# First mixture of a four-layer tower: the shared expert's first group between the router's groups, the expert choice in its second group, and the next layer's weights fetched a stage early

## The chip, the cores and the metric

The kernel is one program on one core of a Trainium2 chip. The metric is the device time of one execution in microseconds (us); the number given for a kernel is the median of its runs.

## What is computed

The reference takes 2048 token numbers, looks up rows of 512 and passes them through four blocks, each with a residual: attention with a feed-forward part, a first mixture of experts, a second attention, a second mixture. The change lies in the first mixture (`xt` is the normalised 2048 x 512 input) and in how the second attention gets its weights:

```python
scores = softmax(xt @ Wg.T)                        # 16 experts in 4 sets
gidx = top_k(scores.reshape(T, 4, 4).max(-1), 2)   # the best 2 sets
topi = top_k(masked, 4)                            # the best 4 experts of those sets
weights = take_along_axis(scores, topi)
h = silu(xt @ W1[e].T) * (xt @ W3[e].T)            # 16 experts of 352
y = sum over chosen e of weights * (h @ W2[e].T)
z = silu(xt @ Ws1.T) * (xt @ Ws3.T) @ Ws2.T        # the shared expert of 704, for every token
out = y + z
```

## The kernel before, in words

The program runs its stages one after the other with a barrier between them. Each engine (PE for matmuls, DVE and ACT for elementwise work, POOL for some elementwise work and for indirect transfers, SP for plain transfers) runs its own list in order, and semaphores tie the lists together. Tokens are handled in four groups of 512, each of four tiles of 128. A product of full precision is made of three passes: every operand is cut into a part (fp32r, ACT's cast) and a rest (operand minus part), and part x part, part x rest and rest x part are added up in PSUM.

`mixture_first_route` is the stage that the change rewrites. Its work, in the order of before:

- For each group: DVE normalises it into the one buffer `a` (`norm_vector`, L95 to L110: statistics, POOL's reciprocal root at L140, then the apply at L107); SP stores `a` to memory (L1559); PE turns it by 16 transposes into `ps_a` (L1745); ACT copies that to `aT` (L1707); PE makes the router's 16 scores (L1751) and turns them back (L1757), with an ACT copy after each (L1710, L1712). `a` may be overwritten when the group is turned and stored.
- Among this, the shared expert's weights come in as six pieces through two buffers `m_raw` (loads L1550, four pieces of up weights with 128x1408, two of down weights with 128x1536). ACT casts a piece (L1720), POOL makes its rest (L1572), and a buffer is loaded again when its rest is made. In POOL's list group g's reciprocal root stands behind the rests of group g-1's pieces.
- When all four groups are scored and all six rests made (waits on `aT_ready`, `r_out`, `cut_rest` ahead of `shared(0, False)`), PE begins the shared expert: for each group six up products (`ps_a`, 24 matmuls each, L1771; two buffers, so product m waits for the hidden rest of product m-2), then four down products (`ps_d`, 18 matmuls each, L1781). Behind each up product ACT does silu (L1725), DVE the gate (L1598), ACT the cast (L1728) and DVE the hidden rest (L1601); behind each down product DVE adds into `h` (L1610).
- DVE's list in group 0 also holds the choice of experts (L1618 to L1666), `routing_vector`, and `routing_slots` (L1021 to L1060: where each token's rows go), which stands ahead of the gate of group 0's last product. When the slots are known, POOL sends 64 indirect transfers (L1120), waits for them, and reads the map back (L1123). After group 3, DVE and PE turn the map into lists (L1684 to L1692) and the stage ends.

`experts` is the next stage: 47 blocks, with SP loading two weight tensors per block (L1189, L1192). `attention_second` is the stage after: SP first loads the four tiles of expert results of group 0 (`combine_load`, L1447) with the loads of four bf16 weights (L1851) between the second and the third tile, then four bias rows (L1855). DVE adds a tile's four results into `h` (L1460) as tiles come in, then normalises the group; ACT casts the weights (L1964) after all eight loads.

Of the kernel before, what the change touches and what calls it, by code (L numbers as in the profile page):

```python
# [1125 lines left out]
def experts(k, d, r, mid, gated):  # L1126
# [53 lines left out]
    with k.nc.Block() as block:  # L1180
        @block.sync
        def _(sp):
# [290 lines left out]
def mixture_first_route(k, d):  # L1473
# [64 lines left out]
    def groups(engine, group):  # L1538

        with engine.Fori(1, GROUPS - 1) as g:  # L1540
            group(g, False)
        group(GROUPS - 1, True)

    with k.nc.Block() as block:
        @block.sync
        def _(sp):
            def load(s):
                if s >= 2:
                    sp.wait_ge(cut_rest, s - 1)
                sp.dma_start(piece(s)[0], d["ws_up"][s, :, :] if s < 4 else d["ws_down"][s - 4, :, :])\  # L1550
                    .then_inc(raw_in[s % 2], 16)

            sp.sem_inc(rows_out, FIRST)
# [3 lines left out]
            for g in range(GROUPS):  # L1557
                sp.wait_ge(a_ready, g + 1)
                sp.dma_start(r.rows[g * GN:(g + 1) * GN, :].rearrange("(j p) n -> p j n", p=P), a[:, :, :])\  # L1559
                    .then_inc(rows_out, 16)  # L1560
                load(2 + g)
            sp.wait_ge(rows_out, FIRST + 16 * GROUPS)

        @block.gpsimd
        def _(pool):
            for g in range(GROUPS):
                if g > 0:
                    norm_gpsimd(pool, k, norm, g - 1)
                for s in pieces_of(g):
                    came, part, rest = piece(s)  # L1570
                    pool.wait_ge(cut, s + 1)
                    pool.tensor_tensor(rest, came, part, ALU.subtract).then_inc(cut_rest, 1)  # L1572
            routing_constants(pool, r, w)
            routing_scatter(pool, r, w)

        @block.vector
        def _(v):
            v.sem_inc(hid_rest, FIRST)
            v.sem_inc(added, FIRST)
            steps = Steps(v, dve)  # L1580
            v.sem_inc(a_ready, 1)
            with steps.loop(GROUPS - 1, 2 * GT) as i:
                wait_alone(v, t_ready, FIRST + (i + 1) * KC, norm.passed)
                wait_alone(v, rows_out, FIRST + 16 * (i + 1), norm.passed)
                norm_vector(v, steps, norm, i, lambda j: tile_of(h, i + 1, j), lambda j: a[:, j, :])\
                    .then_inc(a_ready, 1)
            def rest_of_rows(g):
                for half in range(2):
                    two = slice(2 * half, 2 * half + 2)
                    v.wait_ge(rows_cut, 2 * g + (half + 1))  # L1590
                    v.tensor_tensor(rowsT[1][:, two, :], aT[:, two, bass.ds(g * GN, GN)], rowsT[0][:, two, :],
# [12 lines left out]
            def shared_down(g, last):  # L1604
                if not last:
                    rest_of_rows(g + 1)
                for j in range(GT):
                    v.wait_ge(down_mm, g * GT + (j + 1))
                    t = tile_of(h, g, j)
                    v.tensor_tensor(t, ps_d[j % 2][:, :], t, ALU.add).then_inc(added, 1)  # L1610


            rest_of_rows(0)
            v.wait_ge(r_out, FIRST + GROUPS)
            v.wait_ge(rows_out, FIRST + 16 * GROUPS)
            v.wait_ge(cut_rest, PIECES)

# [3 lines left out]
                            ALU.subtract).then_inc(top_ready, 1)  # L1621
            v.wait_ge(exp_ready, 1)
# [10 lines left out]
                                       AX.X, ALU.max))  # L1633
            steps.settle()
            for t in range(TILES):
                steps.note(v.max(set_best[:, t, :], sets[:, t, :]))
            shared_up(0, 0)
            steps.settle()
            for t in range(TILES):
                steps.note(v.max_index(set_index[:, t, :], set_best[:, t, :], sets[:, t, :]))  # L1640
            v.wait_ge(w.made, routing_made(w))
# [3 lines left out]
            for c, o in ((0, open0), (1, open1)):  # L1645
                steps.note(v.tensor_tensor(o[:, :, :], set_indexf[:, :, c:c + 1].to_broadcast([P, TILES, SETS0]),
                                           w.iota_e[:, :, 0:SETS0].to_broadcast([P, TILES, SETS0]), ALU.is_equal))
            steps.settle()
# [5 lines left out]
            shared_up(0, 1)  # L1654
# [7 lines left out]
            for t in range(TILES):  # L1662
                steps.note(v.max(r.best[:, t, :], allowed[:, t, :]))
            steps.settle()
            for t in range(TILES):
                steps.note(v.max_index(w.index[:, t, :], r.best[:, t, :], allowed[:, t, :]))  # L1666
            shared_up(0, 2)
            steps.settle()
            routing_vector(v, steps, r, w)
            shared_up(0, 3)  # L1670
            shared_up(0, 4)
# [4 lines left out]
            def shared_vector(g, last):  # L1676
                for m in range(nm):
                    shared_up(g, m)
                shared_down(g, last)

            groups(v, shared_vector)
# [13 lines left out]
        def _(act):  # L1695
            act.sem_inc(aT_ready, FIRST)
            act.sem_inc(r_out, FIRST)

            def cut_rows(g):
                for half in range(2):  # L1700
                    two = slice(2 * half, 2 * half + 2)
                    act.copy(rowsT[0][:, two, :], aT[:, two, bass.ds(g * GN, GN)]).then_inc(rows_cut, 1)

            for g in range(GROUPS):
                for half in range(2):
                    act.wait_ge(t_ready, FIRST + g * KC + (2 * half + 2))
                    act.copy(aT[:, 2 * half:2 * half + 2, g * GN:(g + 1) * GN], ps_a[half][:, :, :])\  # L1707
                        .then_inc(aT_ready, 1)
# [886 lines left out]
```

## Time and profile before

| | us |
|---|---|
| median of 3 runs (2310.04 to 2312.78) | 2312.19 |
| the profiled execution | 2309.41 |
| its span, first to last instruction | 2307.6 |
| PE busy | 1961.9 (85%) |
| DVE busy | 1313.3 (57%) |
| ACT busy | 884.6 (38%) |
| POOL busy | 542.7 (24%) |

The profile is of one execution. Times in its rows run from the span's start. Busy shares are averages over stages with quite different limits, so a stage is read by itself. The stage `mixture_first_route` runs from about 826.5 to 1127, `experts` to about 1801, `attention_second` from there. A row of the order of time gives the start, the duration, the engine, the line, the operation with its tiles, and in brackets how long the engine stood idle before it and what ended that.

### The profile page before, as it was taken

How to read it: one execution, taken by the hardware profiler on the slowest of the kernel's cores; microseconds unless marked ns; L12 is line 12 of the kernel's file. 1: busy time of each engine (PE TensorE's matmuls, PEld its weight loads, DVE VectorE, ACT ScalarE, POOL GpSimd, SP SyncE). 2: the span in 40 equal slices, each digit the busy share in tenths (PEclk: the TensorE clock that was granted, in tenths of full speed). 3: DMA queues.
4: the chain of work that ended last, by engine and by line, in shares of the span. 5: the costliest groups of instructions: out<-in, count | busy, mean ns of one | idle time of the engine just before them, and what ended most of it. 6: DMA issues, size and time to landing. Idle time of an engine off the chain costs nothing. (4 is left out here: it accounts for less than half of the span.)

```text
span 2307.6 us, 31705 instructions
## 1 busy us (share of the span) xinstructions
PE 1961.9 (85%) x10735; PEld 1620.2 (70%) x10735; DVE 1313.3 (57%) x2356; ACT 884.6 (38%) x1715; POOL 542.7 (24%) x572
## 2 busy tenths in 40 slices
PE   3989989579999956899699999999999298865991
PEld 2666666468888834677599999999999177734881
DVE  5767566554434433422267766676666578574555
ACT  2544345332222222111156555555555233241331
POOL 4310100240000022470133344333432000002552
PEclk9898898789999988899899999999999599976996
DMA  4200000100100021000366666666673520063446
GB/s 124 74 0 0 0 0 1 60 18 19 37 18 0 0 87 65 1 1 1 140 218 241 229 245 243 248 227 239 246 250 136 196 108 38 0 219 115 137 138 241
DMA packets 62751, 251.59 MB, mean 109 GB/s; under 512 B 12480, under 2 KB 15936, under 8 KB 53344
## 3 DMA queue, kind: packets, MB, share of 16 engines
q1 hardware_dynamic: 36736, 172.52, 21.4%
q0 software_dynamic: 25952, 78.27, 9.5%
q8 instruction: 35, 0.57, 0.1%
q14 instruction: 28, 0.23, 0.0%
HBM read 203.22 MB, written 47.53 MB: 109 GB/s over the span
## 5 line engine op out<-in xcount | busy, mean ns | idle before, releaser
L1400 PE MATMUL m0e_ps_u<-m0e_rowsT,m0e_up_part 128*128 128x256 f32 (+1 forms) x1128 | 318.7, 283 | 5.5 <-DVE m0e_rowsT_rest L1336 5.5
L1400 PE MATMUL m0e_ps_u<-m0e_rowsT,m0e_up_part_rest 128*128 128x256 f32 (+1 forms) x1128 | 318.9, 283 | 0.0
L1400 PE MATMUL m0e_ps_u<-m0e_rowsT_rest,m0e_up_part 128*128 128x256 f32 (+1 forms) x1128 | 317.5, 281 | 0.0
L1400 PEld LDWEIGHTS m0e_ps_u<-m0e_rowsT,m0e_up_part 128*128 128x128 f32 (+1 forms) x1128 | 204.7, 181 | 8.0 <-issue 5.9
L1400 PEld LDWEIGHTS m0e_ps_u<-m0e_rowsT_rest,m0e_up_part 128*128 128x128 f32 (+1 forms) x1128 | 204.8, 182 | 2.2
L1400 PEld LDWEIGHTS m0e_ps_u<-m0e_rowsT,m0e_up_part_rest 128*128 128x128 f32 (+1 forms) x1128 | 204.7, 181 | 0.0
L1330 DVE TENSOR_TENSOR m0e_up_part_rest<-x,m0e_up_part 128x704 fp32r<-128x704 f32 x188 | 166.9, 889 | 46.9 <-ACT m0e_up_part L1276 46.1
L1245 POOL DMA_INDIRECT m_result<-m0e_y,m0e_put x94 | 97.1, 1032 | 247.9 <-DVE m0e_y L1367 233.6
L1276 ACT CAST m0e_up_part<-x 128x704 fp32r<-128x704 f32 x188 | 146.0, 778 | 16.4 <-DMA m0e_down<-in_m_down 16.4
L718 DVE TENSOR_TENSOR h<-ps_p,h 128x512 f32<-128x512 f32 x128 | 88.5, 691 | 105.7 <-PE ps_p L829 103.7
L140 POOL TENSOR_TENSOR norm_rstd<-norm_var_eps,minus_half 128x4 f32<-128x4 f32 x21 | 21.3, 1016 | 514.8 <-DVE norm_var_eps L104 448.6
L1342 DVE TENSOR_TENSOR m0e_hid<-m0e_act_up,m0e_ps_u 128x256 f32<-128x256 f32 x141 | 59.3, 420 | 138.9 <-ACT m0e_act_up L1287 138.9
L1287 ACT ACTIVATE m0e_act_up<-m0e_ps_u 128x256 f32<-128x256 f32 x141 | 53.9, 382 | 211.6 <-PE m0e_ps_u L1400 211.4
L780 ACT ACTIVATE ps_f<-ps_f,ff_bias 128x512 f32<-128x512 f32 x64 | 42.4, 662 | 239.3 <-PE ps_f L816 239.2
L1235 POOL DMA_INDIRECT m0e_xrows<-m_rows,m0e_pick x94 | 118.1, 1256 | 54.3 <-POOL m0e_pick L1232 38.2
L1418 PE MATMUL m0e_ps_d<-m0e_down_part,m0e_hidT 128*128 128x512 f32 (+1 forms) x282 | 115.7, 410 | 0.4 <-DVE m0e_hidT_rest L1348 0.4
L816 PE MATMUL ps_f<-ff_aT,ff_part 128*128 128x512 f32 x256 | 102.7, 401 | 13.1 <-DVE ff_aT_rest L699 8.2
L1418 PE MATMUL m0e_ps_d<-m0e_down_part_rest,m0e_hidT 128*128 128x512 f32 (+1 forms) x282 | 111.8, 396 | 0.0
L1418 PE MATMUL m0e_ps_d<-m0e_down_part,m0e_hidT_rest 128*128 128x512 f32 (+1 forms) x282 | 111.2, 394 | 0.0
L816 PE MATMUL ps_f<-ff_aT,ff_part_rest 128*128 128x512 f32 x256 | 101.8, 398 | 0.0
L816 PE MATMUL ps_f<-ff_aT_rest,ff_part 128*128 128x512 f32 x256 | 101.7, 397 | 0.0
L829 PE MATMUL ps_p<-ff_part,gT 128*128 128x512 f32 x256 | 101.2, 395 | 0.0
(365 smaller groups left out, 4938.9 us busy)
## 6 DMA issues: line engine op xcount, KB each, us to landing
x<-in_m_up SPq DMA_DIRECT2D x47, 1408.0 KB, 6.3
m0e_down<-in_m_down SPq DMA_DIRECT2D x47, 768.0 KB, 9.0
x<-m_result SPq DMA_DIRECT2D x16, 1024.0 KB, 8.0
ff_raw<-in_ff SPq DMA_DIRECT2D x8, 1024.0 KB, 4.8
m_rows<-a SPq DMA_DIRECT2D x8, 1024.0 KB, 6.0
m_y<-m_result SPq DMA_DIRECT2D x16, 512.0 KB, 10.1
m_raw<-in_m_up SPq DMA_DIRECT2D x8, 512.0 KB, 5.0
m_raw<-in_m_down SPq DMA_DIRECT2D x8, 512.0 KB, 5.2
```

The costliest lines, as they stand in the source:

```text
L718: v.tensor_tensor(t, ps_p[j % 2][:, :], t, ALU.add).then_inc(h_done, 1)
L780: act.activation(f, f, ACT.Gelu_apprx_tanh, bias=bias[m // GROUPS % 2][:, c:c + 1])\
L816: mm = pe.matmul(ps_f[m % 2][c][:, :], fc_weights(q, w, a_, c), aT[t][:, a_, g * GN:(g + 1) * GN], start=(a_ == 0 and p == 0), stop=(a_ == ...
L829: mm = pe.matmul(ps_p[j % 2][:, :], gT[m % 2][t][:, c, j * P:(j + 1) * P], proj_weights(q, w, c), start=(c == 0 and p == 0), stop=(c == SC ...
L1235: pool.indirect_dma_start(rows[q][:, j, :], None, r.rows, bass.IndirectOffsetOnAxis(ap=pick[q][:, j:j + 1].bitcast(U32), axis=0)).then_inc ...
L1245: pool.indirect_dma_start(r.result, bass.IndirectOffsetOnAxis(ap=put[q][:, j:j + 1].bitcast(U32), axis=0), y[q][:, j, :], None).then_inc(y ...
L1276: act.copy(part, came).then_inc(cut[q], 1)
L1287: act.activation(act_up[0:size, m, :], ps_u[m][0:size, 0, :], ACT.Silu).then_inc(act_done, 1)
L1330: v.tensor_tensor(rest, came, part, ALU.subtract).then_inc(cut_rest[q], 1)
L1342: v.tensor_tensor(hid[0:size, m, :], act_up[0:size, m, :], ps_u[m][0:size, 1, :], ALU.mult)\
L1400: mm = pe.matmul(ps_u[m][0:size, side, :], up_parts[q][w][:, a, first:first + size], rowsT[x][:, a, :], start=(a == 0 and p == 0), stop=(a ...
L1418: mm = pe.matmul(ps_d[j][:, :], hidT[x][0:size, m, j * P:(j + 1) * P], down_parts[q][w][0:size, m, :], start=(m == 0 and p == 0), stop=(m ...
```

## The change

The same arithmetic is done; only the order and the engine of some of it change.

- Shared expert: the weight pieces are loaded and cut first. PE begins group 0's up products when group 0 and group 1 are turned and the four up pieces are cut; the turning, router product and score turning of groups 1 to 3 stand between group 0's products. Transposes now go through the two `ps_d` buffers, one chunk (512 columns) at a time, with one ACT copy per chunk.
- The six weight rests move from POOL to DVE. DVE normalises groups 1 to 3 in two pieces (statistics early, apply later).
- The expert choice now runs while PE is in group 0's down products and group 1's up products; `routing_slots` stands behind group 1's down products. So POOL's 64 indirect transfers start after it.
- The loops over groups become straight lists.
- `experts` gets a `fetch`: after its third weight load SP issues the four loads of the second attention's bf16 weights, into a tile that now exists through both stages; `attention_second` loads the four result tiles in one go, and ACT casts the weights without waiting for its biases.

```diff
-def experts(k, d, r, mid, gated):
+def experts(k, d, r, mid, gated, fetch=None):
...
             load(1, 0)
+            if fetch is not None:
+                fetch(sp)
             with sp.Fori(0, turns - 1) as i:
...
             load(0)
             load(1)
-            for g in range(GROUPS):
-                sp.wait_ge(a_ready, g + 1)
-                sp.dma_start(r.rows[g * GN:(g + 1) * GN, :].rearrange("(j p) n -> p j n", p=P), a[:, :, :])\
-                    .then_inc(rows_out, 16)
-                load(2 + g)
-            sp.wait_ge(rows_out, FIRST + 16 * GROUPS)
+            store(0)
+            load(2)
+            load(3)
+            store(1)
+            load(4)
+            load(5)
+            store(2)
+            store(3)
...
         def _(pool):
-            for g in range(GROUPS):
-                if g > 0:
-                    norm_gpsimd(pool, k, norm, g - 1)
-                for s in pieces_of(g):
-                    came, part, rest = piece(s)
-                    pool.wait_ge(cut, s + 1)
-                    pool.tensor_tensor(rest, came, part, ALU.subtract).then_inc(cut_rest, 1)
+            norm_gpsimd(pool, k, norm, 0)
             routing_constants(pool, r, w)
+            for g in range(2, GROUPS):
+                norm_gpsimd(pool, k, norm, g - 1)
             routing_scatter(pool, r, w)
...
+            statistics(1)
+            rest_of_weights(0, 1)
             rest_of_rows(0)
-            v.wait_ge(r_out, FIRST + GROUPS)
-            v.wait_ge(rows_out, FIRST + 16 * GROUPS)
-            v.wait_ge(cut_rest, PIECES)
+            apply(1)
+            rest_of_weights(2, 3)
+            statistics(2)
+            rest_of_weights(4, 5)
+            shared_up(0, 0)
+            apply(2)
+            shared_up(0, 1)
+            statistics(3)
+            shared_up(0, 2)
+            apply(3)
+            shared_up(0, 3)
+            shared_up(0, 4)
+            shared_up(0, 5)
+            rest_of_rows(1)
...
+            rest_of_rows(2)
+            for j in range(GT):
+                shared_add(1, j)
             routing_slots(v, steps, r, w, ps_r[:, 0:TILES * E0], ps_q[:, 0:TILES * E0])
-            shared_up(0, 5)
-            shared_down(0, False)
...
+            turn_out(0)
+            cut_rows(0)
+            cut_weights(0)
+            router_out(0)
+            cut_weights(1)
+            scores_out(0)
+            turn_out(1)
+            cut_weights(2, 3, 4, 5)
+            act.wait_ge(cut_rest, PIECES)
+            shared_up(0, 0)
+            router_out(1)
+            shared_up(0, 1)
+            scores_out(1)
+            turn_out(2)
...
+            turn(0)
+            router(0)
+            turn_scores(0)
+            turn(1)
+            pe.wait_ge(rows_rest, 2)
+            pe.wait_ge(cut_rest, UPS)
+            up(0, 0)
+            router(1)
+            up(0, 1)
+            turn_scores(1)
+            turn(2)
+            up(0, 2)
+            router(2)
+            up(0, 3)
+            turn_scores(2)
+            turn(3)
+            up(0, 4)
+            router(3)
+            up(0, 5)
+            turn_scores(3)
             pe.wait_ge(cut_rest, PIECES)
-            shared(0, False)
-            groups(pe, shared)
+            pe.wait_ge(aT_ready, GROUPS * KC)
+            down(0)
...
 def mixture_first_experts(k, d):
-    experts(k, d, k.route0, MID0, True)
+    def fetch(sp):
+        for n in "qkvo":
+            sp.dma_start(k.raw2[n][:, :, :], row_chunks(d["w2" + n])).then_inc(k.raw2_in, 16)
+
+    experts(k, d, k.route0, MID0, True, fetch)
...
-            combine_load(sp, cb, 0, (0, 1))
-            for n in "qkvo":
-                sp.dma_start(raw[n][:, :, :], row_chunks(d["w2" + n])).then_inc(weights_in, 16)
-            combine_load(sp, cb, 0, (2, 3))
+            combine_load(sp, cb, 0)
...
-            act.wait_ge(weights_in, WEIGHTS)
+            act.wait_ge(k.raw2_in, 16 * 4)
```

Two places in DVE's list and one in SP's show the move. First DVE around `routing_slots` before (L1021 is its first instruction, L1060 its last; L1598 and L1601 are the gate and the hidden rest of an up product, L1591 the rest of the next group's rows, L1610 the adds behind the down products):

```order
L1598 TENSOR_TENSOR m_ps_a<-m_raw,m_ps_a 128x512
L1601 TENSOR_TENSOR m_hidT_rest<-m_ps_a,m_hidT 128x512
L1021 MEMSET a 128x16
...
L1060 CAST m_slot<-m_slotf 128x64
L1598 TENSOR_TENSOR m_ps_a<-m_raw,m_ps_a 64x512
L1601 TENSOR_TENSOR m_hidT_rest<-m_ps_a,m_hidT 64x512
L1591 TENSOR_TENSOR m_rowsT_rest<-x,m_rowsT 128x1024 x2
L1610 TENSOR_TENSOR h<-m_ps_d,h 128x512 x4
```

And the same place in the change, which is now in the list behind group 1's last product (L1607, L1610, L1600 and L1616 are the gate, the hidden rest, the rows' rest and the adds):

```order
L1607 TENSOR_TENSOR m_ps_a<-m_raw,m_ps_a 64x512
L1610 TENSOR_TENSOR m_hidT_rest<-m_ps_a,m_hidT 64x512
L1600 TENSOR_TENSOR m_rowsT_rest<-x,m_rowsT 128x1024 x2
L1616 TENSOR_TENSOR h<-m_ps_d,h 128x512 x4
L1021 MEMSET a 128x16
...
L1060 CAST m_slot<-m_slotf 128x64
L1607 TENSOR_TENSOR m_ps_a<-m_raw,m_ps_a 128x512
L1610 TENSOR_TENSOR m_hidT_rest<-m_ps_a,m_hidT 128x512
```

The slots stood ahead of one gate of group 0; they now stand ahead of all gates of group 2 and behind all adds of group 1.

ACT's list at the start of the stage in the change (L1725 copies a turned chunk, L1731 casts group 0's rows, L1746 casts a weight piece, L1735 and L1739 copy scores, L1751 is the first silu with its table):

```order
L1725 COPY x<-m_ps_d 128x512 x4
L1731 CAST m_rowsT<-x 128x1024 x2
L1746 CAST m_ups<-m_raw 128x1408
L1735 COPY m_scoresT<-m_ps_r 16x512
L1746 CAST m_ups<-m_raw 128x1408
L1739 COPY m_scores<-m_ps_q 128x64
L1725 COPY x<-m_ps_d 128x512 x4
L1746 CAST m_ups<-m_raw 128x1408 x2
L1746 CAST m_downs<-m_raw 128x1536 x2
L1751 ACT_TABLE_LOAD
L1751 ACTIVATE m_raw<-m_ps_a 128x512
```

All weight casts now stand behind two groups' copies; before, the last two stood behind four.

SP's list, the transfers from the experts' third load to the second attention's first tiles, as a difference:

```order
 L1192 DMA m0e_down<-in_m_down 128x1536
...
+L1883 DMA raw_q<-in_w2q 128x4x512
+L1883 DMA raw_k<-in_w2k 128x4x512
+L1883 DMA raw_v<-in_w2v 128x4x512
+L1883 DMA raw_o<-in_w2o 128x4x512
...
-L1447 DMA x<-m_result 128x2048 x2
-L1851 DMA raw_q<-in_w2q 128x4x512
...
-L1447 DMA x<-m_result 128x2048 x2
...
+L1449 DMA x<-m_result 128x2048 x4
```

The four weight loads go from between the result tiles to the start of the experts' stage.

## Rows read from the trace of the kernel before

**Rows 1.** Busy time of each engine in one stretch, the stage's start.
```profile
core 0: us, PE busy (x) PEld busy (x) DVE busy (x) ACT busy (x) POOL busy (x), PEclk, DMA share, GB/s
826.40:902.40 76.00, 29.82 (x112) 15.41 (x112) 17.93 (x42) 22.11 (x25) 22.43 (x11) 0.74 0.35 114
```

**Rows 2.** Order of time, PE: turnings, router products, first shared product, ranks.
```profile
826.96 1.96 PE L1745 MATMUL m_ps_a<-ident,a 128*128 128x128 f32 x16 [2.11 <-DVEq L1581]
...
844.88 3.67 PE L1745 MATMUL m_ps_a<-ident,a 128*128 128x128 f32 x16 [9.83 <-DVE a L107]
849.74 5.19 PE L1751 MATMUL m_ps_r<-x,wg 128*16 x8 [1.19 <-ACT x L1707]
...
871.68 3.60 PE L1751 MATMUL m_ps_r<-x,wg 128*16 x8 [1.19 <-ACT x L1707]
...
902.47 0.77 PE L1771 MATMUL m_ps_a<-m_rowsT,m_ups 128*128 128x512 f32 x1 [8.71 <-POOL m_downs_rest L1572]
...
932.87 0.59 PE L1012 MATMUL m_ps_r<-a,m_before_p 128*128 128x256 f32 x2
```

**Rows 3.** Order of time, POOL, DVE and ACT at the stage's start, and landing of the first two loads.
```profile
857.82 6.26 POOL L1572 TENSOR_TENSOR m_ups_rest<-m_raw,m_ups 128x1408 fp32r<-128x1408 f32 x2 [15.03 <-ACT m_ups L1720]
...
842.83 1.91 DVE L107 TENSOR_SCALAR a<-h,norm_mean_var,norm_rstd 128x512 f32 x4 [1.12 <-POOL norm_rstd L140]
...
884.15 2.36 DVE L1591 TENSOR_TENSOR m_rowsT_rest<-x,m_rowsT 128x1024 fp32r<-128x1024 f32 x2
...
837.09 1.36 ACT L1720 CAST m_ups<-m_raw 128x1408 fp32r<-128x1408 f32 x1
...
m_raw<-in_ws_up SPq DMA_DIRECT2D x2, 704.0 KB, 6.3
```

**Rows 4.** The page's groups: a weight rest on DVE in the experts.
```profile
L1330 DVE TENSOR_TENSOR m0e_up_part_rest<-x,m0e_up_part 128x704 fp32r<-128x704 f32 x188 | 166.9, 889 | 46.9 <-ACT m0e_up_part L1276 46.1
```

**Rows 5.** Order of time, ACT: silu of group 0's first two products, groups 2's and 3's first.
```profile
910.67 0.60 ACT L1725 ACTIVATE m_raw<-m_ps_a 128x512 f32<-128x512 f32 x1 [5.64 <-PE m_ps_a L1771]
...
916.27 0.60 ACT L1725 ACTIVATE m_raw<-m_ps_a 128x512 f32<-128x512 f32 x1 [3.65 <-PE m_ps_a L1771]
...
1027.07 0.60 ACT L1725 ACTIVATE m_raw<-m_ps_a 128x512 f32<-128x512 f32 x1 [19.93 <-PE m_ps_a L1771]
...
1078.82 0.60 ACT L1725 ACTIVATE m_raw<-m_ps_a 128x512 f32<-128x512 f32 x1 [19.94 <-PE m_ps_a L1771]
```

**Rows 6.** Order of time, DVE: first and last instruction of routing_slots; PE behind it.
```profile
935.69 0.07 DVE L1021 MEMSET a<- 128x16 f32 x1
...
949.51 0.20 DVE L1060 CAST m_slot<-m_slotf 128x64 int32<-128x64 f32 x1
...
951.68 0.79 PE L1781 MATMUL m_ps_d<-m_downs,m_hidT 64*128 64x512 f32 x1 [8.74 <-DVE m_hidT_rest L1601]
```

**Rows 7.** Order of time, POOL: the 64 transfers and the map; the map's landing; DVE's end.
```profile
950.55 1.05 POOL L1120 DMA_INDIRECT m_map<-m_row_back,m_slot  x1 [46.01 <-DVE m_slot L1060]
...
953.17 1.96 POOL L1120 DMA_INDIRECT m_map<-m_row_back,m_slot  x1 [0.30 <-issue]
...
1037.72 0.57 POOL L1123 DMA_DIRECT2D m_map_sb<-m_map  x1 [4.05 <-DMA m_map<-m_row_back,m_slot]
...
DMA to landing us min/median/max: 2.1/2.1/2.1
...
1124.76 0.69 DVE L1610 TENSOR_TENSOR h<-m_ps_d,h 128x512 f32<-128x512 f32 x1 [3.84 <-PE m_ps_d L1781]
```

**Rows 8.** Order of time, DVE at the third tile in the second attention.
```profile
1817.50 6.80 DVE L1460 SCALAR_TENSOR_TENSOR h<-x,m_weight_group,h 128x512 f32<-128x512 f32 x8 [4.17 <-DMA x<-m_result]
```

**Rows 9.** Busy time in one stretch early in the experts, columns as in rows 1.
```profile
1154.50:1162.00 7.50, 7.50 (x49) 6.69 (x48) 5.94 (x11) 4.89 (x12) 0.00 (x0) 1.00 0.02 8
```

**Rows 10.** The same columns: two stretches of turning and router, and the first products.
```profile
830.00:835.00 5.00, 3.94 (x12) 1.01 (x12) 0.00 (x0) 0.58 (x2) 0.00 (x0) 1.00 1.00 305
845.00:856.00 11.00, 8.90 (x27) 4.22 (x28) 3.02 (x9) 2.60 (x3) 0.00 (x0) 0.64 0.26 96
902.40:907.40 5.00, 4.93 (x12) 3.89 (x13) 3.62 (x23) 1.70 (x2) 1.75 (x8) 0.50 0.04 11
```

More of the change, by code:

```diff
@@ L1536, in down_weights @@
         return downs[part][0:size, m // 3, (m % 3) * D:(m % 3 + 1) * D]
[L1538 to L1542, printed above, removed]
+    UPS = PIECES - 2
     with k.nc.Block() as block:
@@ L1577, in _, with statistics, apply, rest_of_weights @@
         def _(v):
-            v.sem_inc(hid_rest, FIRST)
-            v.sem_inc(added, FIRST)
             steps = Steps(v, dve)
[L1581 to L1586, printed above, removed]
+            def statistics(g):
+                norm_statistics(v, steps, norm, lambda j: h[:, g * GT + j, :])
+            def apply(g):
+                v.wait_ge(t_ready, g * KC)
+                v.wait_ge(rows_out, 16 * g)
+                norm_apply(v, norm, g - 1, lambda j: h[:, g * GT + j, :], lambda j: a[:, j, :]).then_inc(a_ready, 1)
+            def rest_of_weights(*some):
+                for s in some:
+                    came, part, rest = piece(s)
+                    v.wait_ge(cut, s + 1)
+                    v.tensor_tensor(rest, came, part, ALU.subtract).then_inc(cut_rest, 1)
             def rest_of_rows(g):
@@ L1713, in _, with cut_weights @@
                          ps_q[:, 0:GT * E0].rearrange("p (t e) -> p t e", t=GT)).then_inc(r_out, 1)
[L1714 to L1717 removed]
+            def cut_weights(*some):
+                for s in some:
                     came, part, rest = piece(s)
@@ L1720, in _, with shared_up @@
                     act.copy(part, came).then_inc(cut, 1)
[L1722 to L1730 removed]
+            def shared_up(g, m):
+                size = mids[m][1]
+                act.wait_ge(up_mm, g * nm + (m + 1))
+                act.activation(act_up[0:size, m % 2, :], ps_a[m % 2][0:size, 0, :], ACT.Silu).then_inc(act_done, 1)
+                act.wait_ge(hid_made, g * nm + (m + 1))
+                act.copy(hidT[0][0:size, m, :], ps_a[m % 2][0:size, 0, :]).then_inc(hid_cut, 1)
@@ L1732, in _ @@
+            turn_out(3)
+            shared_up(0, 4)
+            router_out(3)
+            shared_up(0, 5)
+            scores_out(3)
+            cut_rows(1)
             act.wait_ge(top_ready, 1)
             act.activation(w.scores[:, :, :], w.scores[:, :, :], ACT.Exp).then_inc(exp_ready, 1)
-            shared_scalar(0, False)
-            groups(act, shared_scalar)
+            for g in range(1, GROUPS):
+                for m in range(nm):
+                    shared_up(g, m)
+                if g + 1 < GROUPS:
+                    cut_rows(g + 1)
@@ L2517, in program @@
             k.route0.weight = k.route0.best = k.sb("m0_best", [P, TILES, 8])
-            run(attention_first, feed_forward, mixture_first_route, mixture_first_experts, attention_second)
+            run(attention_first, feed_forward, mixture_first_route)
+            with k.span():
+                k.raw2 = {n: k.sb(f"raw_{n}", [P, KC, D], BF16) for n in "qkvo"}
+                run(mixture_first_experts, attention_second)
         with k.span():
```

152 lines of the change are left out of this document (84 added, 68 removed).

## The prediction

> **What bounds the kernel now.** First the busy times of the table above: PE has 85% of the span, so what can be won on its path is where PE stands idle. Then the busy times by stretch. In the stage's first 76.0 us, 826.4 to 902.4, PE is busy for 29.8 [rows 1]: groups are normalised, turned and scored one after the other there, while nothing of the shared expert runs. Then the order of time on PE. It shows why: PE waits 9.83 us for DVE's apply of group 1, and the shared expert's first product comes at 902.47 after 8.71 us in which POOL made the last two weight rests [rows 2]. POOL's list explains the waits for the applies: a rest of a 1408-column piece takes it 3.13 [rows 3], and a group's reciprocal root is queued behind those rests.
>
> From 902.47 on PE is the bound, with one gap. Groups 2's and 3's first silus stand 51.75 apart [rows 5]; that is six up products of 5.60 (916.27 less 910.67 [rows 5]), which make 33.6, and 18.15 of down products, with nothing between. Group 2 begins 5.60 before its first silu, at 1021.5, so group 1 began at 969.7 and group 0 took 67.2. It is longer because its first product took 8.1 (902.47 to 910.67 [rows 2, 5]) at a granted clock of 0.50 [rows 10], and because PE waited 8.74 for a hidden rest queued on DVE behind `routing_slots`, which runs from 935.69 to 949.71, 14.0 us [rows 6].
>
> POOL's transfers are hidden: the first starts at 950.55, the map's read is issued at 1037.72, 88.0 after the slots, and lands 2.1 later, 85 before the last add at 1124.76 [rows 7].
>
> **Start of the shared expert.** It now needs groups 0 and 1 turned and four pieces cut. I follow the chain. Group 0 is turned from 826.96 in 1.96 [rows 2]. Its copies end at about 830 and ACT casts its rows until 832. The first piece lands 6.3 after its issue, at about 832.7 [rows 3]; its cast of 1.36 [rows 3], a score copy and the second piece's cast take ACT to 836.0. A rest on DVE was never made at this size: by its 889 ns for 704 columns [rows 4] it would be 1.78 for 1408, by 1.18 for 1024 [rows 3] 1.62. I take 1.6, since the second is nearer in size. DVE ends the second rest at 837.6, the rows' rest (2.36 [rows 3]) at 840.0, group 1's apply (1.91 [rows 3]) at 841.9. PE turns group 1 in the slow 3.67 [rows 2], its last copy is done at 846.2; two more casts, 2.7, and the last rest: 850.5. The first product is due there instead of at 902.5: **-52.0**. Both ends of the rest's price move this by under 1 us; POOL's 3.13 in place of 1.6 would move it by 3.
>
> **Group 0.** The router and turnings now stand inside it: a first product of 8.1, five of 5.6 (28.0), three routers of 3.60 [rows 2] (10.8), three score turnings (1.2 together), two turnings of 1.96 plus some 1.6 of waiting for one-chunk copies through two buffers (7.2), down products 18.2: 73.5 against 67.2, **+6.3**. A turning at the slow 3.67 gives the same, without waits 3.2 less. The rank matmuls leave this group for group 1. They show 0.59 for two that overlap [rows 2], four of them at most 1.2; group 1 gets **+0.9**. Behind the first product stands the last pair of weight pieces: all ACT's silus wait for six rests. I get the first hidden rest at 864, and PE needs its buffer at 871.8: 8 us of cover, and if it is gone, what is late waits on PE one for one. The softmax's table switch now falls into group 1's products, each 5.6 long on PE against 1.3 for a switch, so I cost it at nothing.
>
> **Group 2.** `routing_slots` stands ahead of all gates of group 2, behind group 1's adds. PE can make two up products (11.2) into its two buffers. DVE begins the slots some 0.9 after group 1's last product; they take 14.0 [rows 6], silu, gate, cast and hidden rest 2.1 more. PE waits 0.9 + 14.0 + 2.1 - 11.2 = 5.8, and the restart at the lower clock costs what the stage's first product lost by it, 8.1 less 5.6 = 2.5: **+8.2**. Were the clock kept, 5.8; the highest I can read is 5.8 + 4.1, which is what group 0 of before has left over (67.2 - 8.1 - 28.0 - 18.2 - 8.7). The stage's sum is -36.6, PE's end 1088 in place of 1125.
>
> **The map.** The slots come at about 991.4; plus 88.0 [rows 7] the map's read goes out at 1079.4 and lands at 1081.5, 7 us ahead of the last add. So POOL costs nothing, but caps what the stage could gain at some 7 us more.
>
> **Weights of the second attention.** There DVE waits 4.17 for its third result tile [rows 8], with 2 MB of weights issued ahead of that tile. They are gone from there: **-4.2**; nothing at least, if the result tiles themselves are that slow. In the experts, 1154.5 to 1162.0 has a DMA share of 0.02 [rows 9], right behind the load that the fetch follows. 704 KB landed in 6.3 [rows 3] with other work on the queue, and the stretch at 830 moved 305 GB/s [rows 10], by which 2 MB take 7 us. PE is full there (7.50 of 7.50 [rows 9]), so it costs 0; at worst 4, if the next weights wait for all that does not fit.
>
> **Sum.** -36.6 - 4.2 = -40.8. The profiled execution took 2309.4 and would take 2268.6. It stands 2.8 below the median 2312.2, so the median I forecast is 2312.2 - 40.8, **2271**. What a measurement of this kernel can tell from no change is about 0.2%, 4.6 us.
>
> **A rule against the change.** The row of 845 to 856, where turning and router alternate with short waits, shows a granted clock of 0.64 for an engine busy for 8.90 of 11.00; the row of 830 to 835, with waits as short, shows 1.00 [rows 10]. In the change such work stands between PE's products. The Trainium skill, in "TensorE: Matmul & The Clock Gate", section "A second HAM failure mode: psum-queue depth-cycling", says of another kernel that short idle times between groups of matmuls, with PSUM buffers cycled, made the clock go up and down, at a cost in throughput. By that, group 0 would go at the lower clock. The first of the two rows agrees, the second doesn't; by the rule the sum would be that of the first rival below, by the second row the one above.
>
> **Rivals.** (a) Slower: the clock stays at its lower level (1.2 GHz) through groups 0 and 1, because each turning's waits stop it from rising. At 0.50, 12 matmuls took 5 us [rows 10], 0.42 each, against 5.60 / 24 = 0.233. Then group 0 costs 2.0 (first product wholly slow) + 5 x 4.5 + three routers at 5.19 instead of 3.60 [rows 2], 4.8, + 72 down matmuls x 0.17, 12.1: +41.4, which alone takes the gain away (2312). If it goes on through group 1, 144 x 0.19 + 12.1 = +39 more: 2351. It decides if the clock is still low behind group 0's down products. Against it: 24 dense matmuls stand between one interruption and the next, and the clock rose before within the first such product. 0.02 for no change, 0.03 for slower. (b) The map becomes last. It has 7 us; two of the 64 transfers took 1.96 in place of 0.97 (one is in [rows 7]), and if half of them do, 32 x 1.0 = 32 more, of which 25 show: 2296. I see no reason for more slow ones than now: 0.05. (c) The last weight pieces come late, by 15 us, as their buffers wait for rests on a DVE that also normalises: 7 past the cover, 2278. 0.08. (d) The change doesn't do what it says in the second attention: tile 3 comes no sooner, 2275; 0.10, inside the range. The forecast has the rest, 0.72.
>
> **How the numbers follow.** The low end is the forecast with no turning waits (3.2), the clock kept after the slots (2.5) and a start 5 us sooner, up to the map's cap: 2260. The high end takes (d), (c) and the fetch's worst together, 2286; what lies outside is (a), (b) and about a tenth of the rest. Faster by over 0.2% are the forecast, (b), (c) and (d): 0.95; within 0.2% the first half of (a), 0.02; slower its second half, 0.03.
>
> **What would show it.** The first shared product at about 850, with the clock at 0.50 only for its first 5 us; PE stretches of 70 to 75 us for group 0, 52 to 53 for group 1, 60 for group 2, 51.75 for group 3; one PE wait of about 5.8 for a hidden rest at group 2's third up product; POOL's first transfer near 991, the map's read near 1079, the last add near 1088; and no wait of DVE for the third result tile. It is wrong if the map's landing ends the stage, if PE waits for hidden rests in group 0, or if the clock is under 1.00 in group 0's later products.

## The result and the profile after

| | before | changed |
|---|---|---|
| median, us | 2312.49 (4 runs, 2310.04 to 2313.55) | 2270.29 (4 runs, 2266.98 to 2272.31) |
| ratio of the runs | | 0.9817, 95% interval 0.9804 to 0.983 |
| profiled execution; its span | 2309.41; 2307.6 | 2272.31; 2270.5 |

The forecast was 2271. The two profiled executions differ by 37.1 only, the medians by 42.2. Therefore stretches are compared, each from a landmark of its own: the last add of the stage before (L718), the first shared product, the groups' first silus less one product of 5.60, the stage's last add, the first copy of the second attention, its first rest. Three landmarks of before that stand in no row yet, from the order of time on DVE:

```profile
824.89 0.69 DVE L718 TENSOR_TENSOR h<-ps_p,h 128x512 f32<-128x512 f32 x1 [0.67 <-PE ps_p L829]
...
1801.93 0.17 DVE L1454 COPY m_weight_group<-m_best 128x16 f32<-128x16 f32 x1 [12.85 <-PEq L171]
...
1832.70 1.41 DVE L1885 TENSOR_TENSOR a_aT_rest<-a_ps_a,a_aT 128x512 fp32r<-128x512 f32 x2 [1.96 <-ACT a_aT L1972]
```

| stretch, us | before | forecast | after |
|---|---|---|---|
| L718's last add to the first shared product | 77.6 | -52.0 | 25.95 (-51.6) |
| group 0 | 67.3 | +6.3 | 73.8 (+6.6) |
| group 1 | 51.7 | +0.9 | 52.55 (+0.8) |
| group 2 | 51.75 | +8.2 | 60.1 (+8.3) |
| group 3 to the last add | 51.5 | 0 | 51.5 (0) |
| together, the stage | 299.9 | -36.6 | 263.9 (-35.9) |
| experts | 677.2 | 0 | 675.4 (-1.8) |
| second attention up to its first rest | 30.8 | -4.2 | 26.9 (-3.9) |
| all before L718's add and all after that rest | 1299.8 | 0 | 1304.3 (+4.5) |

The last line is untouched by the change. In the twelve profiles of these kernels L718's last add stands between 824.1 and 829.1, so one profile's whole span says less than its stretches. Order of time of the changed kernel, PE, where a turned group goes through `m_ps_d`:

```profile
843.96 3.76 PE L1796 MATMUL m_ps_d<-ident,a 128*128 128x128 f32 x16 [7.49 <-DVE a L127]
852.95 0.76 PE L1827 MATMUL m_ps_a<-m_rowsT,m_ups 128*128 128x512 f32 x1 [5.22 <-DVE m_ups_rest L1594]
...
861.24 3.61 PE L1807 MATMUL m_ps_r<-x,wg 128*16 128x512 f32 x8
...
870.92 1.09 PE L1796 MATMUL m_ps_d<-ident,a 128*128 128x128 f32 x8
873.28 1.15 PE L1796 MATMUL m_ps_d<-ident,a 128*128 128x128 f32 x8 [1.27 <-ACT x L1725]
...
995.79 0.79 PE L1827 MATMUL m_ps_a<-m_rowsT,m_ups 128*128 128x512 f32 x1 [5.31 <-DVE m_hidT_rest L1610]
```

The 8.71 us wait for POOL's rests [rows 2] has become one of 5.22 for DVE's rest, 50 us earlier. Groups are turned and scored between products. The wait behind `routing_slots` has moved from group 0 [rows 6] to group 2. DVE's list shows its end, and the rests and the apply that stand ahead of the first product:

```profile
827.00 0.69 DVE L718 TENSOR_TENSOR h<-ps_p,h 128x512 f32<-128x512 f32 x1 [0.67 <-PE ps_p L829]
...
838.18 1.62 DVE L1594 TENSOR_TENSOR m_ups_rest<-m_raw,m_ups 128x1408 fp32r<-128x1408 f32 x1 [1.40 <-ACT m_ups L1746]
839.73 2.35 DVE L1600 TENSOR_TENSOR m_rowsT_rest<-x,m_rowsT 128x1024 fp32r<-128x1024 f32 x2
842.00 1.91 DVE L127 TENSOR_SCALAR a<-h,norm_mean_var,norm_rstd 128x512 f32<-128x512 f32 x4
...
864.66 0.69 DVE L1610 TENSOR_TENSOR m_hidT_rest<-m_ps_a,m_hidT 128x512 fp32r<-128x512 f32 x1 [0.65 <-ACT m_hidT L1753]
...
979.76 0.07 DVE L1021 MEMSET a<- 128x16 f32 x1
...
993.60 0.20 DVE L1060 CAST m_slot<-m_slotf 128x64 int32<-128x64 f32 x1
...
1090.93 0.69 DVE L1616 TENSOR_TENSOR h<-m_ps_d,h 128x512 f32<-128x512 f32 x1 [3.85 <-PE m_ps_d L1840]
...
1766.33 0.18 DVE L1456 COPY m_weight_group<-m_best 128x16 f32<-128x16 f32 x1 [12.85 <-PEq L171]
1771.01 13.52 DVE L1462 SCALAR_TENSOR_TENSOR h<-x,m_weight_group,h 128x512 f32<-128x512 f32 x16 [4.51 <-DMA x<-m_result]
...
1793.19 1.41 DVE L1970 TENSOR_TENSOR a_aT_rest<-a_ps_a,a_aT 128x512 fp32r<-128x512 f32 x2 [1.96 <-ACT a_aT L2058]
```

In the row of 1771.01 all four tiles run as one piece; the 4.17 before the third [rows 8] is gone. ACT's first silus of groups 1 to 3 give the groups' lengths:

```profile
932.37 0.60 ACT L1751 ACTIVATE m_raw<-m_ps_a 128x512 f32<-128x512 f32 x1 [16.39 <-PE m_ps_a L1827]
...
984.92 0.60 ACT L1751 ACTIVATE m_raw<-m_ps_a 128x512 f32<-128x512 f32 x1 [19.93 <-PE m_ps_a L1827]
...
1045.01 0.60 ACT L1751 ACTIVATE m_raw<-m_ps_a 128x512 f32<-128x512 f32 x1 [19.95 <-PE m_ps_a L1827]
```

Busy time by stretch, columns as in rows 1: up to the first product, group 0, the rest of group 0 behind its first product, the restart in group 2, and the fetch:

```profile
828.50:852.90 24.40, 9.97 (x44) 5.71 (x44) 13.63 (x20) 12.42 (x16) 2.92 (x9) 0.77 0.66 211
852.90:926.80 73.90, 71.31 (x286) 46.75 (x286) 31.34 (x101) 22.38 (x34) 2.04 (x2) 0.96 0.13 49
...
861.20:926.80 65.60, 63.06 (x263) 40.42 (x262) 25.40 (x91) 19.43 (x32) 1.00 (x1) 1.00 0.09 33
...
996.00:1001.00 5.00, 5.00 (x12) 3.92 (x13) 1.03 (x2) 0.58 (x1) 3.83 (x4) 0.50 0.02 0
...
1112.00:1125.00 13.00, 13.00 (x92) 12.51 (x91) 6.33 (x12) 6.45 (x14) 0.00 (x0) 0.90 1.03 391
```

The clock column decides rival (a): 1.00 for all of group 0 behind its first product, with turnings and routers in it. POOL's map, order of time:

```profile
994.63 1.07 POOL L1120 DMA_INDIRECT m_map<-m_row_back,m_slot  x1 [117.20 <-DVE m_slot L1060]
...
1078.91 0.59 POOL L1123 DMA_DIRECT2D m_map_sb<-m_map  x1 [3.48 <-DMA m_map<-m_row_back,m_slot]
```

It lands 3.4 later (2.1 in [rows 7]), at 1082.3, 8.6 ahead of the last add. It costs nothing.

### The profile page after: what moved, and what is told of

Its sections match the earlier page's. It is cut to its first block and busy times, and to the rows that moved or that the text cites. A ratio compares the mean times of both kernels' runs of the same rounds, so it can differ in the third digit from the quotient of the medians.

```text
span 2270.5 us, 31520 instructions
## 1 busy us (share of the span) xinstructions
PE 1959.5 (86%) x10735; PEld 1615.6 (71%) x10735; DVE 1323.2 (58%) x2362; ACT 886.6 (39%) x1724; POOL 521.1 (23%) x566
## 5 line engine op out<-in xcount | busy, mean ns | idle before, releaser
L718 DVE TENSOR_TENSOR h<-ps_p,h 128x512 f32<-128x512 f32 x128 | 88.4, 691 | 105.7 <-PE ps_p L829 103.7
```

What stands on the lines that cost most here:

```text
L718: v.tensor_tensor(t, ps_p[j % 2][:, :], t, ALU.add).then_inc(h_done, 1)
```

## The experiments

Medians of 5 runs (12 for the fetch alone), ratios to the kernel before on the same chip with their 95% intervals, and the stage from L718's last add to its own last add in each profile:

| kernel | median | ratio | stage |
|---|---|---|---|
| change again | 2269.85 | 0.9814 (0.98 to 0.9827) | 262.75 |
| slots in pieces | 2264.25 | 0.979 (0.9776 to 0.9803) | 254.8 |
| no fetch | 2274.01 | 0.983 (0.9816 to 0.9843) | 264.0 |
| all groups first | 2274.75 | 0.9843 (0.9829 to 0.9856) | 267.1 |
| rests on POOL | 2272.16 | 0.9834 (0.9821 to 0.9847) | 264.7 |
| all groups first, store earlier | 2268.5 | 0.9815 (0.9802 to 0.9828) | 258.6 |
| fetch alone, on the kernel before | 2306.77 | 0.9983 (0.9974 to 0.9993) | 299.9 |
| early apply and slots in pieces | 2260.25 | 0.9785 (0.9772 to 0.9798) | 253.4 |
| all groups first, store, slots in pieces | 2259.03 | 0.9771 (0.9757 to 0.9784) | 252.4 |
| the same with early applies and stores | 2258.16 | 0.9768 (0.9755 to 0.9781) | 249.5 |

**The change again.**

> The changed kernel once more, beside the next three. Theory: 2270 us again (its four runs lay between 2267.0 and 2272.3); the next three are read against this one.

2269.85. Its stage is 1.2 shorter than in the first profile, which is about how far one execution of a stage can be trusted.

**What the slots cost.**

```diff
             shared_up(1, 4)
-            shared_up(1, 5)
-            rest_of_rows(2)
-            for j in range(GT):
-                shared_add(1, j)
-            routing_slots(v, steps, r, w, ps_r[...], ps_q[...])
+            def between(n):
+                if n == 0:
+                    shared_up(1, 5)
+                    rest_of_rows(2)
+                shared_add(1, n)
+            routing_slots(v, steps, r, w, ps_r[...], ps_q[...], between)
+            shared_add(1, 3)
```

`between(0)`, `between(1)` and `between(2)` are called inside `routing_slots` behind the counts, behind the block ends and ahead of the slots.

> The changed kernel with routing_slots cut into four pieces, put ahead of group 1's last gate and between the adds of group 1, where DVE stands idle. Theory (PE's 5.3 us wait at group 2's third product and its restart at the lower clock are all that the slots cost): that wait is gone, group 2 takes 51.75 us as group 3 does instead of 60.1, POOL's first transfer starts about 14 us earlier, and the time is 2270 - 8.3 = 2262. Rival (the 14 us only move: late adds now hold PE up in group 1's down products or at group 2's first ones): group 1 grows by what group 2 loses, and the time stays within 2 us of the change.

Group 2's and group 3's first silus of this kernel:

```profile
985.90 0.60 ACT L1758 ACTIVATE m_raw<-m_ps_a 128x512 f32<-128x512 f32 x1 [19.85 <-PE m_ps_a L1834]
...
1037.64 0.60 ACT L1758 ACTIVATE m_raw<-m_ps_a 128x512 f32<-128x512 f32 x1 [19.94 <-PE m_ps_a L1834]
```

They stand 51.74 apart, against 59.6 in the change beside it, and group 1 is as long as there (52.56 in both): the stage is 7.9 shorter, as the theory had it, and the rival falls. The median fell by 5.6 only. In that profile the untouched stretches took 3.8 more than in the change's beside it, so the missing 2.3 lie within what those vary by.

**The fetch, both ways.**

```diff
-    experts(k, d, k.route0, MID0, True, fetch)
+    experts(k, d, k.route0, MID0, True)
...
-            combine_load(sp, cb, 0)
+            combine_load(sp, cb, 0, (0, 1))
+            for n in "qkvo":
+                sp.dma_start(raw[n][:, :, :], row_chunks(d["w2" + n])).then_inc(k.raw2_in, 16)
+            combine_load(sp, cb, 0, (2, 3))
```

> The changed kernel with the four weight loads of the second attention put back between the result tiles; the casts still do not wait for the biases. Theory (the loads between the tiles were what DVE waited for): a DVE wait of about 4 us ahead of the third tile is back and the time is 2270 + 4 = 2274. Rival 1 (the gain came from the casts, which no longer wait for the biases): 2270, since they still don't. Rival 2 (the fetch slows the experts by what it saves later): 2270, with the experts' stage shorter by 4.

DVE in the second attention of this kernel:

```profile
1770.45 6.80 DVE L1462 SCALAR_TENSOR_TENSOR h<-x,m_weight_group,h 128x512 f32<-128x512 f32 x8 [4.36 <-DMA x<-m_result]
1781.40 6.81 DVE L1462 SCALAR_TENSOR_TENSOR h<-x,m_weight_group,h 128x512 f32<-128x512 f32 x8 [4.16 <-DMA x<-m_result]
```

The wait of 4.16 is back, and the time is 4.2 above the change beside it: rival 1 falls. The experts took 675.3 without the fetch, and 675.4 and 676.9 with it in the two profiles of the change: nothing shows of rival 2. The converse is the kernel before with the changed `experts` and `attention_second`, and the old `mixture_first_route`:

```diff
-    experts(k, d, k.route0, MID0, True)
+    experts(k, d, k.route0, MID0, True, fetch)
```

> The kernel before with the fetch of the second attention's weights alone. Theory (the two parts of the change add up): 2312.5 - 4 = 2308.5, DVE without a wait ahead of the third result tile. Rival (the fetch pays only because the first mixture's end moved): 2312.

2306.77 against 2310.84 for the kernel before in that job, 4.1 less, its interval clear of 1; the stretch to the first rest is 26.4 against 30.8. So the fetch is worth its 4 us by itself.

**Whether the turnings between the products pay.**

```diff
             turn(1)
+            router(1)
+            turn_scores(1)
+            turn(2)
...
+            turn_scores(3)
             pe.wait_ge(rows_rest, 2)
             pe.wait_ge(cut_rest, UPS)
-            up(0, 0)
-            router(1)
-            up(0, 1)
...
-            turn_scores(3)
+            for m in range(nm):
+                up(0, m)
```

with DVE's and ACT's lists in the same order.

> The changed kernel with groups 1 to 3 turned and scored ahead of the first shared product instead of between group 0's products; rests on DVE, loads and choice as in the change. Theory A (what paid was that the applies and the weights no longer wait for each other through POOL's queue, and the turnings between the products only move PE's work): the first shared product comes at about 872 to 874 instead of 853, group 0 takes 54.3 instead of 73.8, and the time is within 3 us of the change. Theory B (the turnings between the products are what fills PE's idle time): the first product comes at 885 or later, and the time is 2280 or more.

2274.75, between the two: 4.9 more than the change, its first product 52.0 after L718's add and not 45 to 47. DVE's order of time has the main cause, group 3's apply:

```profile
867.38 1.92 DVE L127 TENSOR_SCALAR a<-h,norm_mean_var,norm_rstd 128x512 f32<-128x512 f32 x4 [9.90 <-DMA m_rows<-a]
```

It waits for the store of group 2, which stands behind a weight load in SP's list, and that load waits for a rest. The next kernel moves that store and nothing else:

```diff
             load(4)
-            load(5)
             store(2)
+            load(5)
             store(3)
```

> The kernel that turns and scores all groups ahead of the first product, with the store of group 2 moved ahead of the last weight load in SP's list. Theory (turning between the products saves nothing; that kernel was slower only because group 3's apply waited 9.9 us for a store queued behind a load): the apply of group 3 and the first product come 5 to 6 us sooner and the time is 2 us under that of the changed kernel, 2268. Rival (the turnings between the products fill PE's idle time): the store is no longer waited for but the first product still comes so late that the time stays at 2273 or more.

Group 3's apply, and the busy times up to the first product and in group 0:

```profile
859.21 1.91 DVE L127 TENSOR_SCALAR a<-h,norm_mean_var,norm_rstd 128x512 f32<-128x512 f32 x4 [2.02 <-DMA m_rows<-a]
```

```profile
827.90:870.00 42.10, 26.48 (x113) 12.18 (x113) 26.55 (x47) 21.19 (x31) 6.26 (x11) 0.88 0.62 208
870.00:922.00 52.00, 52.00 (x218) 38.93 (x218) 18.37 (x73) 13.47 (x19) 0.00 (x0) 1.00 0.00 1
```

The wait fell from 9.90 to 2.02 and the first product came 8.4 earlier. Not all of that is the store. PE's router product of group 1, which stands ahead of it, took 6.13 in the first of the two profiles and 3.61 in the second:

```profile
847.81 6.13 PE L1803 MATMUL m_ps_r<-x,wg 128*16 128x512 f32 x8 [0.68 <-ACT x L1722]
```

```profile
847.97 3.61 PE L1803 MATMUL m_ps_r<-x,wg 128*16 128x512 f32 x8 [0.68 <-ACT x L1722]
```

The granted clock from 847.8 to 853.9 was 0.58 there and 1.00 here. In a run further down that has the store in its new place and this product at 6.06, the first shared product comes 44.55 after L718's add, 7.4 earlier than the 52.0.

The stage is 258.6 against 262.75 and 263.9 of the change. In whole times the two cannot be told apart (ratios 0.9815, and 0.9814 and 0.9817 of the change). What is shown is that the rival falls: with no turning between products the kernel is no slower. The same stretch of the kernel before, columns again as in rows 1, its group 0:

```profile
902.40:969.70 67.30, 58.48 (x221) 43.58 (x222) 38.71 (x187) 10.69 (x16) 16.64 (x23) 0.86 0.01 2
```

From 1.5 us after L718's add to the end of group 0 PE has this idle and busy time: before, 46.2 + 8.8 = 55.0 idle (76.00 less 29.82 [rows 1], 67.30 less 58.48) and 88.3 busy; the change, 14.4 + 2.6 = 17.0 and 81.3; this kernel, 15.6 + 0 and 78.5. So of the 45.0 us by which the change shortens that stretch (143.3 to 98.3), 38.0 are idle time and 7.0 are busy time. Of the busy time 0.9 went to group 1 with the rank matmuls; the rest is not split up, but group 0 shows a clock of 0.96 in place of 0.86. The idle time is as short with all groups turned first as with turnings between products.

Where the idle time of the kernel before came from is read from DVE at its start (L99 begins a group's statistics, L107 is the apply):

```profile
837.66 2.47 DVE L99 BATCH_NORM_STATS2 norm_stats<-h 128x6 f32 x4 [12.09 <-DMA m_rows<-a]
...
865.08 1.91 DVE L107 TENSOR_SCALAR a<-h,norm_mean_var,norm_rstd 128x512 f32 x4 [12.56 <-POOL norm_rstd L140]
...
882.32 1.92 DVE L107 TENSOR_SCALAR a<-h,norm_mean_var,norm_rstd 128x512 f32 x4 [6.82 <-POOL norm_rstd L140]
```

That kernel and the one with the earlier store both turn and score all four groups ahead of the first product, which comes 77.6 and 43.55 after L718's add, 34.0 apart. In the kernel before DVE waits 12.56 and 6.82 for POOL's reciprocal root, queued behind rests, and PE 8.71 for the last rests [rows 2]: 28.1 together, and none of these three waits is left in the kernel with the earlier store. The statistics of group 1 waited for group 0's store, not for POOL; in the change they no longer stand behind it. The orders were not changed one at a time, so what each is worth alone is not shown.

**Where the rests are made.**

```diff
             norm_gpsimd(pool, k, norm, 0)
+            rest_of_weights(0, 1, 2, 3)
+            norm_gpsimd(pool, k, norm, 1)
+            rest_of_weights(4, 5)
+            norm_gpsimd(pool, k, norm, 2)
             routing_constants(pool, r, w)
...
             statistics(1)
-            rest_of_weights(0, 1)
             rest_of_rows(0)
             apply(1)
-            rest_of_weights(2, 3)
             statistics(2)
-            rest_of_weights(4, 5)
```

> The changed kernel with all six weight rests on POOL again, a group's reciprocal root ahead of the rests of the pieces behind it; DVE's list loses them, all else as in the change. Theory (it is the order that counts; on DVE the first two rests stand ahead of group 1's apply, which is as bad as POOL's 3.1 us each): group 1's apply comes some 5 us earlier (it then waits for the store), the last rest some 3 us later behind the cast, and the first shared product within 2 us of the change's; time 2268 to 2272. Rival (the faster rests on DVE are what brought the start forward): 1.5 us more for each rest on the chain, first product 3 to 6 us later, and the silu's wait for all six shows as a wait of PE; 2274 or more.

POOL's rests and DVE's apply of this kernel:

```profile
833.70 6.26 POOL L1576 TENSOR_TENSOR m_ups_rest<-m_raw,m_ups 128x1408 fp32r<-128x1408 f32 x2 [2.79 <-ACT m_ups L1745]
847.39 6.25 POOL L1576 TENSOR_TENSOR m_ups_rest<-m_raw,m_ups 128x1408 fp32r<-128x1408 f32 x2 [7.43 <-ACT m_ups L1745]
```

```profile
837.65 3.96 DVE L127 TENSOR_SCALAR a<-h,norm_mean_var,norm_rstd 128x512 f32<-128x512 f32 x4 [4.37 <-issue]
```

Neither side is right. The first product comes 2.7 later than in the change (28.65 after L718's add, which stands at 825.14 here), group 0 is 0.4 to 1.2 shorter, the stage 0.8 to 2.0 longer, the median 1.9 to 2.3 above the change's. The apply ended 16.5 after L718's add (837.65 + 3.96 - 825.14) against 16.9 in the change, where the theory had it 5 sooner. It began 2.5 sooner, 12.5 after that add, and then took 3.96 in place of 1.91. The row names no releaser for the 4.37 ahead of it, but DVE's list waits ahead of the apply for group 0's store, which was issued at 828.14 and landed 9.4 later, at 837.5: that store is the bound, as the theory said in its brackets. Then the last rest on POOL, done at 853.6, ended PE's wait. Of the 51.6 us at the stage's start, then, some 3 belong to the engine and the rest to the order of the lists; some 17.6 of that rest are turnings and scores that only moved behind the first product (43.55 with them ahead of it, 25.95 without). In whole times the interval of this kernel overlaps that of the change.

**Three faster kernels.**

```diff
             statistics(1)
-            rest_of_weights(0, 1)
             rest_of_rows(0)
+            rest_of_weights(0)
             apply(1)
+            rest_of_weights(1)
             rest_of_weights(2, 3)
```

on top of the slots in pieces.

> The changed kernel with the slots in pieces between group 1's adds, and with DVE's list at the start as: statistics, rows' rest, first weight rest, group 1's apply, and only then the second weight rest. Theory (group 1's apply stood behind two rests and the rows' rest, and its turning is on the chain to the first product): the apply comes about 2 us and the first product about 3 us earlier than in the change; with the 8 us of the slots the time is 2270 - 11 = 2259. Rival (the third and fourth loads, which wait for the first two rests, bound the chain instead): no gain over the split slots alone, whose stage was 7.9 us shorter: 2262 to 2264.

2260.25. Both sides hold in part: the apply came 2.4 earlier after L718's add (12.6 against 15.0), the first product only 1.3 (24.7). The cast of the fourth piece shows the rest: it now waits for its load. And the apply now waits for group 0's store:

```profile
838.14 1.92 DVE L127 TENSOR_SCALAR a<-h,norm_mean_var,norm_rstd 128x512 f32<-128x512 f32 x4 [2.64 <-DMA m_rows<-a]
```

```profile
847.03 1.36 ACT L1754 CAST m_ups<-m_raw 128x1408 fp32r<-128x1408 f32 x1 [1.44 <-DMA m_raw<-in_ws_up]
```

The next takes the kernel with all groups first and the earlier store, with the slots in pieces as above:

> The kernel that turns and scores all groups first, with the earlier store, and the slots in pieces between group 1's adds. Theory (the two gains lie in different groups and add up): the stage is 258.6 - 7.2 = 251.4 from the last add of the stage before to its own last add, and the time about 2261. Rival (the map's landing becomes last, since the stage ends sooner): POOL's map read lands after the last add.

2259.03; the stage is 252.4, 1.0 over the theory, since this profile's first product came that much later (44.55 against 43.55), behind the router product of 6.06 named above, at a granted clock of 0.59. The map's read was issued at 1060.9, 18 us ahead of the last add. The last one also brings applies and stores forward:

```diff
             store(0)
             load(2)
-            load(3)
             store(1)
-            load(4)
+            load(3)
             store(2)
+            load(4)
             load(5)
             store(3)
...
             statistics(1)
-            rest_of_weights(0, 1)
             rest_of_rows(0)
+            rest_of_weights(0)
             apply(1)
+            rest_of_weights(1)
             statistics(2)
-            rest_of_weights(2)
             apply(2)
+            rest_of_weights(2)
```

> The same with group 1's apply ahead of the second weight rest and group 2's ahead of the third, and each store ahead of the next weight load in SP's list. Theory (PE's 7.6 us wait for group 1's apply is the largest idle time left at the start, and with no product waiting for the weights until all groups are scored, the loads do not bound the chain here): the applies come 2.5 to 3 us earlier, the stage is about 248.5, and the time 2258. Rival (the stores, each 5 to 6 us from apply to apply, bound the chain already): the first apply comes earlier, the second and third do not, and the time is that of the run before it.

The three applies begin 12.6, 20.3 and 29.3 after L718's add, against 15.1, 24.3 and 31.3 in the run before, so in the trace the rival falls. The first of them now waits 2.60 for group 0's store. The stage is 249.5, 3.0 less than in the run before. The whole time, 2258.16, is 0.9 less, which the intervals can't tell from none. It is the fastest kernel of this study, 0.9768 of the kernel before and about 12 us under the change.

## Why the prediction was right, point by point

The forecast was 2271 and the time 2270.3. The stage and the second attention gave 39.8 us of the 40.8 forecast, and no term of that sum is off by more than 0.4, so the total is not right by errors that cancel. The 2.4 between these 39.8 and the 42.2 of the medians are in no term; the untouched stretches vary by that much.

- **Start of the shared expert**: -52.0 forecast, -51.6 measured. The rest on DVE took 1.62 for 1408 columns, the lower of the two bounds, which I took. "POOL's 3.13 in place of 1.6 would move it by 3": the run with rests on POOL moved it by 2.7, the last two rests there taking 6.25 in place of 3.16 with their casts 0.4 sooner.
- **Group 0**: +6.3 and +6.6. A turning took 3.51 from its first to its last transpose (870.92 to 874.43) for 3.6 forecast; the first hidden rest came at 865.4, which is 863.2 in the forecast's time (L718's add stands 2.1 later in this profile), for 864, and 9 us ahead of the product at 874.2 that needs its buffer.
- **Group 2**: +8.2 and +8.3. The wait is 5.31 for 5.8; what is left, 60.09 - 51.75 - 5.31 = 3.0, is the restart, for 2.5. The split slots show that both belong to `routing_slots`: with the wait gone the group takes 51.74.
- **Map**: margin 8.6 for 7. The transfers took 84.3 from first to read, and none of the 64 took more than 1.13, so rival (b) did not come.
- **Second attention and fetch**: -4.2 and -3.9; taking the fetch out or putting it in alone moved the time by 4.2 and 4.1. The four loads took longer than the 7 us forecast, 17 from the first issue at 1111.1 to the last landing at 1128.5. It cost nothing, as forecast: the experts' PE was busy for 13.00 of 13.00 us in the middle of that.
- **Rival (a)**, the clock: decided against by the row of 861.2 to 926.8. Rival (c) did not come: the last rest was made at 861.6. Rival (d) did not come: the third tile is not waited for.

One reading of the prediction is right in part only. It says that POOL's list explains the waits for the applies. For groups 2 and 3 it does (12.56 and 6.82), but the wait of 9.83 that it names is for group 1's apply, and there DVE's statistics had waited 12.09 for group 0's store; the root cost 1.12 [rows 3]. The sum does not use this reading: it follows the new lists.

One thing the sum left open, and the runs settled: it priced the turnings between the products as the change has them and did not ask whether they are needed. They aren't. With the lists in their new order and no turning between products, the waits for POOL's root and for its rests are gone as well, and the kernel is as fast.

## What to carry to other kernels

Idle time of an engine can be filled with other work, or the waits that cause it can be taken away. Here a better order of the waits in DVE's, POOL's and SP's lists, with the rests on DVE, gave as short an idle time on PE as mixing two chains did. Before an edit that interleaves, try the plain order with every wait's queue looked through: one store moved ahead of one load was worth 7 to 8 us at the first product. A long run of small instructions on a helper engine (14 us of slots) can be cut at the points where that engine must serve the bottleneck; here that made the stage 7.9 us shorter.

## What the runs showed of the hardware

In the run with the rests on POOL, the four instructions of DVE's apply (128x512 fp32 each) took 3.96, against 1.91 in the change. All of the excess lies in the first: it took 2.58, the others 0.54 each, overlapping. POOL was then in the second of two subtracts of 128x1408, from 833.70 to 839.96 together; the first instruction of the apply began within it, at 837.65, and ended 0.27 after it. The Trainium skill, in "SBUF — State Buffer", section "SBUF: two separate sides", says that the two engines share a port pair as an exclusive lock: of a DVE instruction in a two-port mode and a GpSimd (POOL) instruction, the one that starts first holds it for the whole instruction, and the other fully blocks. The 2.58 agrees. Which mode the apply ran in no run shows, and that the port is the cause was not tried by itself.

In the kernel before this cost next to nothing. DVE's short instruction ahead of group 1's reciprocal root (L104) took 1.01 there and ended with POOL's rest, against 0.17 in the change; the three applies took 1.91 or 1.92, since each waits for a root that stands behind POOL's rests anyway.

Group 0's store of 1024 KB, issued right behind two weight loads of 704 KB each on SP's queue, landed 9.4 to 9.6 after its issue in ten of the profiles, the kernel before and the change among them; the store of group 1 in the kernel before landed after 4.3. Where the apply of group 1 was brought forward it began 12.5 or 12.6 after L718's add, when this store had landed. Whether the store would land sooner ahead of the two loads was not tried.
